# Two transformer layers on one core: the deviation of x1 is stored beside its rows

**Profile.** One profiled execution on the slowest core, in us unless ns is written; L12 is line 12 of the kernel. 1 busy time (PEld: TensorE's weight loads), 2 busy tenths in 40 slices (PEclk: granted clock), 3 DMA queues, 4 the chain that ended last, 5 costly groups with the idle time before them and its releaser, 6 DMA issues.

```text
span 798.7 us, 20931 instructions
## 1 busy us (share of the span) xinstructions
PE 625.3 (78%) x6008; PEld 357.5 (45%) x6009; DVE 485.1 (61%) x1428; ACT 414.9 (52%) x974; POOL 436.9 (55%) x926
## 2 busy tenths in 40 slices
PE   2799999998997796667786668776768888279993
PEld 1455555555554443323333233333334444179993
DVE  1354777677774456666755656654657773547773
ACT  2124666566664344456544455454556667056773
POOL 6034666666665555525445556445556557437774
PEclk9999999999997677798868898878788899589998
DMA  4645686345442333233224334234333310233320
GB/s 109 122 105 103 161 190 132 82 100 112 111 99 63 82 81 81 55 81 74 58 59 88 68 68 85 64 69 87 57 76 81 81 44 22 100 92 90 91 83 13
DMA packets 76620, 68.31 MB, mean 86 GB/s; under 512 B 10724, under 2 KB 67703, under 8 KB 76544
## 3 DMA queue, kind: packets, MB, share of 16 engines
q1 hardware_dynamic: 67632, 55.76, 33.0%
q10 hardware_dynamic: 5952, 4.73, 2.5%
q0 software_dynamic: 2960, 6.91, 2.5%
HBM read 44.34 MB, written 22.69 MB: 84 GB/s over the span
## 4 chain that ended last, share of the span: by engine, by line
PE 57%; DMA 13%; DVE 8%; issue 7%; SPq 5%; ACT 5%; POOL 4%; ACTq 0%; DVEq 0%; POOLq 0%
PE ps_max L496 12%; DMA xin<-x_dram 11%; PE ps_acc L565 11%; PE ps_max L503 5%; DVE negmax L961 5%; PE ps_mv L586 4%; PE ps_x L613 4%; SPq L403 3%; PE ps_max L758 3%; PE ps_acc L637 3%; PE ps_acc L770 3%; PE ps_exp L534 2%; PE ps_acc L623 2%; PE ps_acc L630 2%; PE ps_exp L758 2%
## 5 line engine op out<-in xcount | busy, mean ns | idle before, releaser
L961 DVE TENSOR_REDUCE negmax<-ps_max 128x2 f32<-128x512 f32 (+1 forms) x448 | 303.2, 684 | 158.3 <-PE ps_max L503 83.2
L796 ACT ACTIVATE probs<-ps_exp 128x512 f32<-128x512 f32 x448 | 259.2, 595 | 180.3 <-PE ps_exp L534 173.9
L496 PE MATMUL ps_max<-qk_ops 48*128 48x256 bf16 (+1 forms) x1024 | 190.1, 287 | 122.7 <-DVE negmax L961 91.1
L534 PE MATMUL ps_exp<-qk_ops 51*128 51x256 bf16 (+1 forms) x1024 | 180.7, 282 | 2.1 <-ACT probs L796 1.7
L496 PEld LDWEIGHTS ps_max<-qk_ops 48*128 48x128 bf16 x1024 | 65.9, 99 | 217.4 <-issue 105.2
L565 PE MATMUL ps_acc<-probs,v_aug 128*32 128x256 f32 (+1 forms) x2048 | 141.3, 399 | 0.8 <-POOL probs L1313 0.6
L1313 POOL TENSOR_SCALAR_AFFINE_SELECT probs<-probs 128x256 f32<-128x256 f32 (+1 forms) x192 | 90.6, 483 | 92.4 <-ACT probs L796 91.4
L565 PEld LDWEIGHTS ps_acc<-probs,v_aug 128*32 128x32 f32 x2048 | 57.5, 118 | 63.1 <-issue 35.0
L503 PE MATMUL ps_max<-causal_g,shifted_b 64*128 64x256 bf16 (+2 forms) x384 | 85.0, 306 | 0.0
L534 PEld LDWEIGHTS ps_exp<-qk_ops 51*128 51x128 bf16 x1024 | 64.8, 98 | 7.0 <-ACT probs L796 5.4
L1403 POOL DMA_INDIRECT rows_dram<-rows,slot_u x32 | 33.1, 1036 | 57.5 <-DVE slot_u L1144 51.9
(11 more groups left out here) (143 smaller groups left out, 998.8 us busy)
## 6 DMA issues: line engine op xcount, KB each, us to landing
parts_dram<-parts SPq DMA_DIRECT2D x32, 384.0 KB, 3.0
qk_ops<-parts_dram SPq DMA_DIRECT2D x64, 192.0 KB
qk_ops<-parts_dram SPq DMA_DIRECT2D x64, 128.0 KB
trow<-rows_dram SPq DMA_DIRECT2D x39, 130.0 KB, 2.1
qk_ops<-parts_dram SPq DMA_DIRECT2D x64, 64.0 KB
xin<-in_L_attn_x_dram SPq DMA_DIRECT2D x16, 128.0 KB, 5.9
xres<-in_L_attn_x_dram SPq DMA_DIRECT2D x16, 128.0 KB, 2.4
w_all<-in_L_ffn_w_dram ACTq DMA_DIRECT2D x8, 256.0 KB, 3.8
```

What stands on the lines that cost most here:

```text
L496: last = nc.tensor.matmul(bank[:, a * nk:(a + 1) * nk], q_ops[at:at + PAIR_ROWS, r, h, blk * P:(blk + 1) * P], k_ops[at:at + PAIR_ROWS, r, ...
L534: last = nc.tensor.matmul(bank[:, w * nq:(w + 1) * nq], k_ops[at:end, r, h, kb * P:(kb + 1) * P], q_ops[at:end, r, h, q0:S], start=(w == 0 ...
L796: nc.scalar.activation(probs[:, hf, u], ps_exp[u % 2][:], ACT.Exp, scale=SCALE).then_inc(exp_done, 1)
L961: nc.vector.tensor_reduce(dst, src, AX.X, ALU.max, negate=True).then_inc(max_reduced, 1)
```

**Starting point.**

| | before |
|---|---|
| time, median of 3 (lowest, highest) | 803.84 us (802.92, 808.47) |
| profiled execution: its time, its span | 800.51 us, 798.7 us |
| busy: TensorE, VectorE, ScalarE, GpSimd | 625.3, 485.1, 414.9, 436.9 us |
| chain that ended last: TensorE, DMA, VectorE | 57%, 13%, 8% of the span |
| of it, the input of the second layer (`xin<-x_dram`) | 11% |

**Task.**

```python
x = L0_attn_x                                   # (16, 256, 128) float32
x = _layernorm(x + attn(x), axis=-1)            # layer 1; the result is x1
x = _layernorm(x + ffn(x), axis=-1)             # layer 2
def ffn(x):
    hn = layernorm(x, ln1_g, ln1_b)             # statistics of x1 again
    x = x + (softmax(q @ k.T / sqrt(8)) @ v) @ wo + bo      # 16 heads of 8, q, k, v from hn
    hn2 = layernorm(x, ln2_g, ln2_b)
    return x + expert[argmax(hn2 @ gate_w + gate_b)](hn2)
```

**Modification.** The first layer's normalised rows get a 129th column, in which GpSimd puts the reciprocal deviation of x1 that the second layer will use. It is computed from the variance v and the reciprocal deviation r of the row before normalisation: the variance of x1 is v * r * r, its mean is taken as zero. The second layer loads the wider rows and multiplies by the column; its input statistics are gone. In every slot the load of the input moves ahead of the operand loads.

```diff
+X1_ROW = D + 1
...
-        x1_dram = nc.dram_tensor("x1_dram", [B, S, D], F32).ap()
+        x1_dram = nc.dram_tensor("x1_dram", [B, S, X1_ROW], F32).ap()
-        xin = sb("xin", [P, 2, BLK, D])
+        xin = sb("xin", [P, 2, BLK, X1_ROW])
-        yn = sb("yn", [P, 2, BLK, D])
+        yn = sb("yn", [P, 2, BLK, X1_ROW])
...
 # SyncE, store_x1
                 hold(sp, y_normed, 2 * i + par - 1)
+                hold(sp, x1_rstd, 2 * i + par - 1)
...
 # SyncE
             def slot(i, par, n):
+                if is_job(n + 4) and n > -3:
+                    load_input(i, par, n, 4)
                 if is_job(n + 2):
                     load_ops(i, par, n, 2, 0)
                     load_ops(i, par, n, 2, 1)
                 if is_job(n - 2) and layer_of(n - 2) == 0:
                     store_x1(i, par, n)
-                if is_job(n + 4) and n > -3:
-                    load_input(i, par, n, 4)
...
 # VectorE, first half of a slot
-                        if u == 0 and is_job(n + 4) and layer_of(n + 4) == 1:
-                            input_statistics(i, par, n)
-                        if u == 1 and is_job(n + 4) and layer_of(n + 4) == 1:
-                            input_mean_var(i, par, n)
...
 # GpSimd
+            def deviation_of_normed(i, par, n):
+                job = 2 * i + par - 1
+                g, p = i + (par - 1) // 2, (par - 1) % 2
+                hold(pool, y_rstd, job + 1)
+                nc.gpsimd.tensor_tensor(again_y[:], mv_y[:, :, 1], rstd_y[:], ALU.mult).then_inc(x1_again, 1)
+                hold(pool, x1_again, 3 * job + 1)
+                nc.gpsimd.tensor_tensor(again_y[:], again_y[:], rstd_y[:], ALU.mult).then_inc(x1_again, 1)
+                hold(pool, x1_again, 3 * job + 2)
+                nc.gpsimd.tensor_scalar(again_y[:], again_y[:], EPS, None, ALU.add).then_inc(x1_again, 1)
+                hold(pool, x1_again, 3 * job + 3)
+                if n >= 3:
+                    hold(pool, x1_out[p], 16 * g)
+                nc.gpsimd.tensor_tensor(yn[:, p, :, D], again_y[:], minus_half[:], ALU.pow).then_inc(x1_rstd, 1)
             def normalise_input(i, par, n):
                 job = 2 * i + par + 4 - B
-                hold(pool, in_moments, job + 1)
-                nc.gpsimd.tensor_scalar(ve_in[:], mv_in[:, :, 1], EPS, None, ALU.add).then_inc(in_var, 1)
-                hold(pool, in_var, job + 1)
-                nc.gpsimd.tensor_tensor(rstd_in[:], ve_in[:], minus_half[:], ALU.pow).then_inc(in_rstd, 1)
-                hold(pool, in_rstd, job + 1)
+                hold(pool, xin_in[p], 16 * (i + 3))
...
-                    ins = nc.gpsimd.tensor_scalar(xhat[:, blk], xin[:, p, blk], mv_in[:, blk, 0:1], rstd_in[:, blk:blk + 1],
-                                                  ALU.subtract, ALU.mult)
+                    ins = nc.gpsimd.tensor_scalar(xhat[:, blk], xin[:, p, blk, 0:D], xin[:, p, blk, D:D + 1], None, ALU.mult)
...
 # GpSimd, second half of a slot
+                    if u == 5 and hf == 1 and is_job(n - 1) and layer_of(n - 1) == 0:
+                        deviation_of_normed(i, par, n)
```

More of the change, by code:

```diff
@@ L181, in seq_postln_kernel @@
         y = sb("y", [P, BLK, D])
[L182 to L185, removed]
         st_y = sb("st_y", [P, BLK, 6])
@@ L189, in seq_postln_kernel @@
         rstd_y = sb("rstd_y", [P, BLK])
-        yn = sb("yn", [P, 2, BLK, D])
+        yn = sb("yn", [P, 2, BLK, X1_ROW])
+        again_y = sb("again_y", [P, BLK])
         yn_rows = sb("yn_rows", [P, BLK, D])
@@ L290, in seq_postln_kernel @@
         y_normed = sem("y_normed")
[L291 to L294, removed]
+        x1_again = sem("x1_again")
+        x1_rstd = sem("x1_rstd")
         xhat_ready = sem("xhat_ready")
@@ L358, in load_input @@
                 if layer_of(k) == 0:
-                    src = x[2 * g + p]
+                    src, to = x[2 * g + p], xin[:, p, :, 0:D]
                 else:
                     hold(sp, x1_out[p], 16 * (g - B // 2 + 1))
-                    src = x1_dram[2 * g + p - B]
-                sp.dma_start(xin[:, p], src.rearrange("(b p) f -> p b f", p=P)).then_inc(xin_in[p], 16)
+                    src, to = x1_dram[2 * g + p - B], xin[:, p]
+                sp.dma_start(to, src.rearrange("(b p) f -> p b f", p=P)).then_inc(xin_in[p], 16)
             def load_residual(i, par, n):
@@ L372, in load_residual @@
                 else:
-                    src = x1_dram[2 * i + par - B]
+                    src = x1_dram[2 * i + par - B][:, 0:D]
                 sp.dma_start(xres[:, par], src.rearrange("(b p) f -> p b f", p=P)).then_inc(xres_in[par], 16)
@@ L595, in turn_x @@
                     pe.wait_ge(xin_in[p], 16 * (i + 3))
-                    src = xin[:, p]
+                    src = xin[:, p, :, 0:D]
                 else:
@@ L1052, in normalise_y @@
                 for blk in range(BLK):
-                    ins = nc.vector.tensor_scalar(yn[:, p, blk], y[:, blk], mv_y[:, blk, 0:1], rstd_y[:, blk:blk + 1],
+                    ins = nc.vector.tensor_scalar(yn[:, p, blk, 0:D], y[:, blk], mv_y[:, blk, 0:1], rstd_y[:, blk:blk + 1],
                                                   ALU.subtract, ALU.mult)
@@ L1072, in make_last_rows @@
                                         ALU.add).then_inc(rows_ready, 1)
[L1074 to L1093, removed]
             def route(i, par, n, step):
@@ L1356, in y_deviation @@
                 nc.gpsimd.tensor_tensor(rstd_y[:], ve_y[:], minus_half[:], ALU.pow).then_inc(y_rstd, 1)
+            def deviation_of_normed(i, par, n):
[11 more added lines that the diff above has]
+                nc.gpsimd.tensor_tensor(yn[:, p, :, D], again_y[:], minus_half[:], ALU.pow).then_inc(x1_rstd, 1)
             def normalise_input(i, par, n):
                 job = 2 * i + par + 4 - B
-                hold(pool, in_moments, job + 1)
-                nc.gpsimd.tensor_scalar(ve_in[:], mv_in[:, :, 1], EPS, None, ALU.add).then_inc(in_var, 1)
-                hold(pool, in_var, job + 1)
-                nc.gpsimd.tensor_tensor(rstd_in[:], ve_in[:], minus_half[:], ALU.pow).then_inc(in_rstd, 1)
-                hold(pool, in_rstd, job + 1)
+                p = par
+                hold(pool, xin_in[p], 16 * (i + 3))
                 if n + 4 > B:
                     hold(pool, x_turned, job + B)
-                p = par
                 for blk in range(BLK):
-                    ins = nc.gpsimd.tensor_scalar(xhat[:, blk], xin[:, p, blk], mv_in[:, blk, 0:1], rstd_in[:, blk:blk + 1],
-                                                  ALU.subtract, ALU.mult)
+                    ins = nc.gpsimd.tensor_scalar(xhat[:, blk], xin[:, p, blk, 0:D], xin[:, p, blk, D:D + 1], None, ALU.mult)
                 ins.then_inc(xhat_ready, 1)
```

**Outcome.** New time over old: 0.9093, so faster.

| | before | after |
|---|---|---|
| time, median of 3 (lowest, highest) | 803.84 us (802.92, 808.47) | 734.06 us (730.05, 741.66) |
| profiled execution: its time, its span | 800.51, 798.7 us | 741.66, 739.5 us |
| slots 0 to 11, first layer | 174.61 us | 183.07 us |
| slots 11 to 27, those with a second-layer input | 371.53 us | 303.65 us |
| slots 27 to 31 | 65.53 us | 65.48 us |

The ratio is 0.9093, with a 95% interval of 0.8994 to 0.9192. The slots are measured in the traces, from one residual load to the next, as in the earlier trace rows. The profiled execution of the changed kernel is the slowest of its three, and that of the kernel before is faster than each of its timed runs, so the traces differ by less (59.2 us) than the medians (69.8 us).

What follows compares the result with a forecast made beforehand. In the second layer VectorE, waiting for a late input transfer before its statistics, was taken to hold up TensorE. 803.84 us less 61 us for the waits plus 3 us for GpSimd's new work gave 746 us, range 732 to 765.

Steps and rivals of the forecast that it cites:

- The main cause: Second layer: VectorE's statistics wait for an input sent behind six operand loads, 69.6 us in 15 waits, holding up TensorE.
- The control: Residual loads around 590 us, after which no input is loaded: 23.49 us a slot with the stall, 19.74 us without.
- The second-layer term: Second-layer slots: taking the wait and the statistics off VectorE saves 4.1 us for each of 15 waits, 61 us.
- The first-layer term: First-layer slots: GpSimd's four operations take some 1.9 us, mostly in idle time; 0.2 us a slot shows, 3 us.

**Where the prediction was right, and which terms were off.**

The prediction was 746 us, with 732 to 765 us as its range; the median was 734.06 us, at the lower edge, and the ratio 0.9093 of 803.84 us is 731 us, just below it. The step that failed is the price of the removed waits: 61 us were put down, and the traces show 67.9 and 72.0 us, because TensorE also ran slower behind each wait. The small cost of the new work, put at 3 us, was 8.5 us or more, by a pause that wasn't foreseen. These two errors have opposite signs and nearly cancel in the traces; that part of the nearness is luck. Why the medians lie another 10 us further apart than the traces isn't shown.

**The main cause was named rightly.** In the second layer VectorE stood still in nearly every slot for an input transfer that was issued behind six operand loads, 69.6 us in 15 waits, and the row maxima and TensorE stood behind it. Three runs show this. With the load moved ahead and nothing else changed, the kernel took 730.1 us, 0.9102 of before. With the statistics dropped and the load left late, it took 739.97 us, 0.9245. With the wait put back on VectorE in that kernel, for data that it doesn't read, it took 820.14 us. The statistics' own work is not the main cause.

**The control was right.** The prediction took the slot after the last input load as what every slot would cost: 19.74 us before. In the changed kernel the slot with the load took 19.96 us and the one without it 19.67 us.

**The second-layer term was too small.** It was put at 4.1 us for each of 15 waits, a value between one pair of slots (3.75 us) and the mean wait (4.64 us); the product is 61.5 us. The changed kernel was traced twice. Slots 11 to 27, those with a second-layer input, took 371.53 us before and 303.65 and 299.55 us after: 67.9 and 72.0 us less, so 4.5 and 4.8 us for each wait. The pair was a cheap one: in slots 16 to 26 the kernel before took 23.87 us a slot in the mean, the pair's slot 23.49 us. And slots 12 to 15, where the first layer's job still runs while the second layer's input is made ready, were priced like the others. They took 94.37 us before and 70.18 us in the second trace of the changed kernel: 24.2 us for four long waits, about 6 us each. VectorE's timeline there (start us, us, engine, line, work, in brackets the wait before):

```profile
245.51 0.49 DVE L1082 BATCH_NORM_STATS2 st_in<-xin 128x6 f32<-128x128 f32 x2 [4.26 <-DMA xin<-x_dram]
...
268.95 0.49 DVE L1082 BATCH_NORM_STATS2 st_in<-xin 128x6 f32<-128x128 f32 x2 [4.76 <-DMA xin<-x_dram]
...
292.74 0.49 DVE L1082 BATCH_NORM_STATS2 st_in<-xin 128x6 f32<-128x128 f32 x2 [0.43 <-DMA xin<-x_dram]
...
312.83 0.49 DVE L1082 BATCH_NORM_STATS2 st_in<-xin 128x6 f32<-128x128 f32 x2 [5.07 <-DMA xin<-x_dram]
...
335.12 0.49 DVE L1082 BATCH_NORM_STATS2 st_in<-xin 128x6 f32<-128x128 f32 x2 [4.60 <-DMA xin<-x_dram]
```

What a wait costs beyond its length is the granted clock of TensorE. The stage view of the kernel before, for the stretch around the end of the second of these waits (stretch, then busy time of PE, PEld, DVE, ACT and POOL with counts, granted clock, DMA share, GB/s):

```profile
267.00:275.00 8.00, 4.91 (x30) 2.75 (x30) 4.07 (x14) 2.04 (x4) 2.10 (x6) 0.50 0.28 82
```

Here the granted clock, the share of full speed that TensorE was given, was 0.50, the lower of its two levels (1.2 of 2.4 GHz); a value between 0.50 and 1.00 is a mean over time at both. Slots 11 to 27 in the kernel before, then in the two traces of the changed kernel:

```profile
229.49:601.02 371.53, 274.70 (x2568) 133.40 (x2564) 220.72 (x649) 186.15 (x389) 191.95 (x397) 0.81 0.35 72
```

```profile
237.04:540.69 303.65, 263.18 (x2568) 128.64 (x2564) 215.92 (x585) 185.92 (x389) 181.01 (x392) 0.85 0.41 89
```

```profile
242.54:542.09 299.55, 259.11 (x2568) 126.50 (x2564) 215.15 (x585) 185.36 (x389) 180.36 (x392) 0.87 0.42 90
```

TensorE's idle time, the stretch less its busy time, fell by 56.4 us in both traces. The rest, 11.5 and 15.6 us, is busy time: the same 2568 matmuls ran at 0.85 and 0.87 instead of 0.81. The wait that was put back shows the same the other way, beside the kernel without it: TensorE was idle for 57.5 us more, and busy for 20.2 us more at 0.79 instead of 0.86. The waits thus cost most of their length (56.4 of 69.6 us) and then slower work behind them. The clock doesn't hang on these waits alone: in slots 12 to 15 of the first trace of the changed kernel it was 0.73, and they took 77.55 us without any wait for the input; why isn't shown.

The Trainium skill, in "TensorE: Matmul & The Clock Gate", section "HAM oscillation — how this bites in real kernels", tells of a kernel whose wait for each transfer lets the clock fall, so that every tile starts slow. By that rule a removed wait brings more than its length; the trace agrees, with 0.50 at the wait's end and 11.5 to 15.6 us less busy time without the waits.

**The first-layer term was too small as well, on the other side.** It was put at 3 us: 0.2 us in each slot, because GpSimd's four new operations (2.0 us) would fit into its idle time. Slot by slot that held better than forecast: most first-layer slots stayed at 15.0 us. But the operations made the loop longer, and at its one jump back GpSimd stood still for 6.56 us; TensorE waited 6.6 us for its split maxima and then ran at a lower clock (0.81 in the next 19 us, 1.00 in the slot before). That cost about 10 us: with GpSimd's loop written out, the same operations took 724.63 us where the changed kernel took 734.58 us beside it. Nothing in the trace of before pointed to it, and the prediction had no term for code.

**What stays open.** The two terms as traced, -67.9 and +8.5 us, add up to -59.4 us, near the 59.2 us between the two traced executions and near the -58 us of the forecast. The medians differ by 69.8 us. The other 10 us lie in executions of which there is no trace, so their cause isn't shown. In the traces some slots are 3 to 8 us longer than the same slots of other executions, at places that change, which is of that size; in one of them, in the first layer, TensorE was busy throughout at a granted clock of 0.55, where the same 177 matmuls took 13.93 us at 1.00 in the slot before.

**What to carry to other kernels.**

An engine that works in order pays for a late transfer with everything behind it in its list: look for who waits, and what stands behind the wait, before you price the waiting instruction itself. Try the order of the issues first: here two moved lines gave what the new column and the dropped statistics were to give. Take the price from slots of the same trace that lack the wait, over all the slots with it and not one pair, and add what TensorE loses at a lower clock behind the wait. When work is added to a loop, read the engine's idle time where the loop jumps back.

**What the runs showed of the hardware.**

- The second layer's input transfer of 128 KB landed in 6.6 us (median) when it was issued behind six operand loads on the same queue, and in 2.2 us when it was issued ahead of them with no other edit (2.3 us with 129 KB in the changed kernel).
- Waits of VectorE that held TensorE up, 85.1 us in 16 slots, made TensorE idle for 57.5 us more and busy for 20.2 us more with the same matmuls, at a mean granted clock of 0.79 instead of 0.86.
- GpSimd stood still for 6.3 to 6.6 us at a loop's jump back, once the four operations in each of the loop's four slots had been added; written out, the same list had no such pause, though it is longer. The instruction queue q14 made 16 transfers from 60 to 250 us with the pause and 10 or 11 without it. The Trainium skill, in "Advanced Engine Details and Errata", section "ISA Cache", gives an engine's instruction store as two lines of 256 instructions. A loop that has outgrown it would have to be fetched again at the jump, which fits the pause and the added transfers; the number of instructions in the loop was neither counted nor varied step by step, so this explanation is not shown.
- GpSimd's normalising operation on 128x128 took 800 ns (median) with two operations in one instruction and about 610 ns with one.
